# Interleaved dequantisation passes, one bend of three tiles on VectorE, re-placed weight steps, turned tokens in two banks, last roots by ScalarE

### What does this kernel compute?

```python
# x: (8, 256, 512); 32 heads of 16; hidden width 1792; absmax: one float per 64 weights
def attn(x):
    q, k, v = (x @ W.T + b for each)                    # split into 32 heads
    scores = einsum('bhqd,bhkd->bhqk', q, k) / sqrt(16)  # causal
    return softmax(scores) @ v @ Wo.T + bo
def dequant_nf4(q, absmax, shape):
    w = NF4_CODE[q.reshape(-1)]                          # a table of 16 values
    return (w.reshape(-1, 64) * absmax[:, None]).reshape(shape)
def ffn(x):
    g, u = x @ Wg.T, x @ Wu.T                            # Wg, Wu, Wd by dequant_nf4
    return (silu(g) * u) @ Wd.T
x = layernorm(x + attn(x))
x = layernorm(x + ffn(x))
```

### Which lines change?

The steps of ScalarE are interleaved: between the passes of unit u stand the first bends of unit u+1, each bend with a semaphore of its own. For units 10, 13 and 16 (tiles 5, 8 and 11) the bend of chain b is done by VectorE in two passes (`line`, `fold`). Both lists of `FILLS` are new. The transposed tokens are put into two PSUM banks of two 128-blocks each and copied out by two instructions. The inverse roots of the second layer norm, done by GpSimd before, are now a Sqrt on ScalarE and a reciprocal on VectorE.

```diff
--- before.py
+++ after.py
@@ -45,7 +45,8 @@
 UNITS += [(tile, n * TILE // 2, TILE // 2) for tile in range(1, HALVED) for n in range(2)]
 UNITS += [(tile, 0, TILE) for tile in range(HALVED, MT - 1)]
 UNITS += [(MT - 1, n * D, D) for n in range(3)]
-BENT_BY_DVE = ()
+BENT_BY_DVE = (10, 13, 16)
+BENDS = ("a", 0), ("b", 0), ("a", 1), ("a", 2), ("a", 3)
 SIDES = 3
 LOADED = 3
 HELD = 1, 4
@@ -78,20 +79,21 @@
         self.side = sb("side", [P, SIDES, TILE], F32)
         self.codes_loaded = [sem(f"codes_loaded{u}") for u in range(len(UNITS))]
         self.scales_loaded = [sem(f"scales_loaded{u}") for u in range(len(UNITS))]
-        self.bent, self.clamped, self.joined, self.scaled = sem("bent"), sem("clamped"), sem("joined"), sem("scaled")
+        self.bent = {(chain, n): sem(f"bent_{chain}{n}") for chain, n in BENDS}
+        self.clamped, self.joined, self.scaled = sem("clamped"), sem("joined"), sem("scaled")
         self.lined, self.folded = sem("lined"), sem("folded")
 
     def act_steps(self):
-        return [(u, chain, n) for u in range(len(UNITS))
-                for chain, n in (("a", 0), ("b", 0), ("a", 1), ("a", 2), ("a", 3))
-                if chain == "a" or u not in BENT_BY_DVE]
+
+        steps = [(0, "a", 0), (0, "b", 0)]
+        for u in range(len(UNITS)):
+            steps += [(u, "a", 1), (u + 1, "a", 0), (u, "a", 2), (u + 1, "b", 0), (u, "a", 3)]
+        return [(u, chain, n) for u, chain, n in steps
+                if u < len(UNITS) and (chain == "a" or u not in BENT_BY_DVE)]
 
     def dve_steps(self):
         return [(u, step) for u in range(len(UNITS))
                 for step in (("line", "fold") if u in BENT_BY_DVE else ()) + ("clamp", "join", "scale")]
-
-    def bends(self, u, chain, n):
-        return self.act_steps().index((u, chain, n)) + 1
 
     def place(self, u):
         tile, start, width = UNITS[u]
@@ -126,30 +128,33 @@
                 tile, start, width = UNITS[u]
                 act.wait_ge(self.joined, last_unit(tile - SIDES, start + width) + 1)
             if chain == "b":
-                act.wait_ge(self.bent, self.bends(u, "a", 0))
+                act.wait_ge(self.bent["a", 0], u + 1)
             of = self.place(u).bitcast(I32)
         else:
-            act.wait_ge(self.bent, self.bends(u, chain, n - 1))
+            act.wait_ge(self.bent[chain, n - 1], u + 1)
             of = to
-        self.nc.scalar.activation(to, of, ACT.Prelu, bias=bias, scale=scale, alpha=slope).then_inc(self.bent, 1)
+        self.nc.scalar.activation(to, of, ACT.Prelu, bias=bias, scale=scale, alpha=slope).then_inc(
+            self.bent[chain, n], 1)
 
     def dve_step(self, dve, u, step):
         to, aside = self.place(u), self.aside(u)
         scale, bias, slope = CHAIN_B[0]
         folds = sum(of <= u for of in BENT_BY_DVE)
         if step == "line":
-            dve.wait_ge(self.bent, self.bends(u, "a", 0))
+            dve.wait_ge(self.bent["a", 0], u + 1)
             self.nc.vector.tensor_scalar(to, to.bitcast(I32), scale, bias, ALU.mult, ALU.add).then_inc(self.lined, 1)
         elif step == "fold":
             dve.wait_ge(self.lined, folds)
             self.nc.vector.scalar_tensor_tensor(to, to, slope, to, ALU.mult, ALU.max).then_inc(self.folded, 1)
         elif step == "clamp":
-            dve.wait_ge(self.bent, self.bends(u, "a", len(CHAIN_A) - 1))
+            dve.wait_ge(self.bent["a", len(CHAIN_A) - 1], u + 1)
             self.nc.vector.tensor_scalar(aside, aside, *CLAMP, ALU.max, ALU.min).then_inc(self.clamped, 1)
         elif step == "join":
             dve.wait_ge(self.clamped, u + 1)
             if u in BENT_BY_DVE:
                 dve.wait_ge(self.folded, folds)
+            else:
+                dve.wait_ge(self.bent["b", 0], u + 1 - folds)
             self.nc.vector.scalar_tensor_tensor(to, to, FLOOR, aside, ALU.max, ALU.add).then_inc(self.joined, 1)
         else:
             dve.wait_ge(self.joined, u + 1)
@@ -160,11 +165,11 @@
 
 FILLS = {
     'act': [
-        25, 6, 6, 6, 4, 1, 1, 1, 6, 2, 1, 2, 3, 2, 5, 2, 6, 2, 2, 5, 1, 13, 2, 1,
+        23, 6, 6, 7, 3, 0, 2, 1, 6, 2, 1, 0, 7, 0, 4, 2, 5, 4, 4, 2, 15, 2, 0, 0,
     ],
     'dve': [
-        0, 0, 0, 0, 1, 0, 0, 0, 0, 1, 0, 0, 0, 0, 0, 0, 0, 0, 0, 0, 0, 0, 0, 6, 0, 0, 0, 3, 0, 0, 0, 0, 6, 0,
-        0, 1, 1, 0, 0, 1, 2, 1, 3, 0, 4, 0, 5, 2, 0, 3, 4, 1, 2, 4, 0, 8, 2, 2,
+        0, 0, 0, 0, 0, 1, 0, 0, 1, 1, 0, 0, 0, 0, 0, 0, 0, 0, 1, 0, 0, 0, 1, 3, 0, 0, 0, 3, 0, 0, 0, 0, 5, 0,
+        0, 1, 0, 0, 2, 1, 1, 1, 4, 0, 3, 4, 2, 1, 5, 1, 4, 5, 2, 3, 6, 1, 1, 5,
     ],
 }
 KEYED = ("q", 0), ("q", 1), ("q", 2), ("q", 3), ("k", 0), ("q", 4), ("k", 1), ("q", 5), ("k", 2), ("q", 6), ("k", 3), \
@@ -261,8 +266,8 @@
         st_done, exp_done, cleared, pv_done = sem("st_done"), sem("exp_done"), sem("cleared"), sem("pv_done")
         inverted, at_done = sem("inverted"), sem("at_done")
         o_done, bo_added, z_done = sem("o_done"), sem("bo_added"), sem("z_done")
-        stats_done, moments_done, root_step, rs_done, x1_done = (sem("stats_done"), sem("moments_done"),
-                                                                 sem("root_step"), sem("rs_done"), sem("x1_done"))
+        stats_done, moments_done, root_step, root_done, rs_done, x1_done = (sem("stats_done"), sem("moments_done"),
+                                                                 sem("root_step"), sem("root_done"), sem("rs_done"), sem("x1_done"))
         newton, xt_done, xt_copied = sem("newton"), sem("xt_done"), sem("xt_copied")
         gate_done, up_done, silu_done, hid_done = sem("gate_done"), sem("up_done"), sem("silu_done"), sem("hid_done")
         down_done, added, stored = sem("down_done"), sem("added"), sem("stored")
@@ -377,7 +382,7 @@
                 nc.gpsimd.tensor_tensor(y[:, t], y[:, t], bo[:], ALU.add).then_inc(bo_added, 1)
             for i in range(3, QUADS):
                 clear_future(i)
-            for n in range(2 * QT):
+            for n in range(QT):
                 root(n)
 
         @block.scalar
@@ -392,9 +397,11 @@
                 nc.scalar.activation(pt[:, i % 3], quad, ACT.Exp, scale=HD ** -0.5).then_inc(exp_done, 1)
             for t in range(QT):
                 fill()
-                act.wait_ge(xt_done, t + 1)
-                nc.scalar.activation(xt[:, :, t * P:(t + 1) * P], ps_x[t][:].rearrange("p (k n) -> p k n", k=KT),
-                                     ACT.Copy).then_inc(xt_copied, 1)
+                for half, bank in enumerate((ps_x[t], ps_o[t])):
+                    act.wait_ge(xt_done, 2 * t + half + 1)
+                    nc.scalar.activation(xt[:, 2 * half:2 * half + 2, t * P:(t + 1) * P],
+                                         bank[:, 0:2 * P].rearrange("p (k n) -> p k n", k=2),
+                                         ACT.Copy).then_inc(xt_copied, 1)
             for j in range(MT):
                 fill()
                 act.wait_ge(gate_done, j + 1)
@@ -402,6 +409,10 @@
                     act.wait_ge(hid_done, j - 1)
                 nc.scalar.activation(silu_g[:, j % 2], gate_up_bank(j)[:, 0, 0:L], ACT.Silu).then_inc(silu_done, 1)
             fill()
+            for n in range(QT, 2 * QT):
+                act.wait_ge(moments_done, n + 1)
+                nc.scalar.activation(rs[:, 0, n:n + 1], moments[:, n, 1:2], ACT.Sqrt, bias=consts[:, 0:1],
+                                     scale=1.0).then_inc(root_done, 1)
 
         @block.vector
         def _(dve):
@@ -484,6 +495,9 @@
 
             def normalise(n):
                 root, negative, factor, inverse = (rs[:, k, n:n + 1] for k in range(1, 5))
+                if n >= QT:
+                    dve.wait_ge(root_done, n - QT + 1)
+                    nc.vector.reciprocal(root, rs[:, 0, n:n + 1]).then_inc(rs_done, 1)
                 dve.wait_ge(rs_done, n + 1)
                 dve.wait_ge(newton, 3 * n + 1)
                 nc.vector.scalar_tensor_tensor(factor, root, negative, root, ALU.mult, ALU.mult).then_inc(newton, 1)
@@ -687,16 +701,20 @@
 
             def turn_tokens(t):
                 pe.wait_ge(x1_done, t + 1)
-                for k in range(KT):
-                    done = nc.tensor.transpose(ps_x[t][:, k * P:(k + 1) * P], y[:, t, k * P:(k + 1) * P], ident[:])
-                done.then_inc(xt_done, 1)
-
-            def gate_up(j, cols=slice(0, L), last=True):
+                for half, bank in enumerate((ps_x[t], ps_o[t])):
+                    for k in range(2):
+                        column = (2 * half + k) * P
+                        done = nc.tensor.transpose(bank[:, k * P:(k + 1) * P], y[:, t, column:column + P], ident[:])
+                    done.then_inc(xt_done, 1)
+
+            def gate_up(j, cols=slice(0, L), last=True, copied=None):
                 if j >= 2:
                     pe.wait_ge(hid_done, j - 1)
                 for matrix, done_sem in ((0, gate_done), (1, up_done)):
                     pe.wait_ge(deq.scaled, last_unit(j, (matrix + 1) * D) + 1)
```

(8 more changed lines are left out.)

### What did one profiled run look like?

The page is one execution under the profiler, slowest core; times in us unless marked ns, Lnnn a source line. Parts: engine busy times, 40 slices in busy tenths (PEclk is TensorE's granted clock), DMA queues, the critical chain, the costliest instruction groups (busy, mean ns, idle before and its releaser), DMA issues.

```text
span 168.4 us, 2646 instructions; the slowest of 8 cores (163.7 to 168.4 us)
## 1 busy us (share of the span) xinstructions
PE 146.9 (87%) x1032; PEld 103.6 (61%) x1032; DVE 119.1 (71%) x164; ACT 124.2 (74%) x131; POOL 22.7 (13%) x44
## 2 busy tenths in 40 slices
PE   7999999999895999785997899999999699399940
PEld 7877787554564655235975487676777387177630
DVE  5337796889899888777999818858565619805572
ACT  3069999999995787996999559999999859920000
POOL 8300000240840243311000000000000000000021
PEclk9999999999998799999999789999999999879997
DMA  5999989999999950068466530541505000000011
GB/s 39 304 281 308 352 257 338 306 385 313 305 277 351 338 217 11 0 216 348 159 191 227 204 153 4 185 127 61 187 14 173 0 4 0 2 0 0 0 62 62
DMA packets 8795, 28.48 MB, mean 169 GB/s; under 512 B 1104, under 2 KB 1872, under 8 KB 8528
## 3 DMA queue, kind: packets, MB, share of 16 engines
q1 hardware_dynamic: 8784, 28.32, 52.2%
HBM read 27.79 MB, written 0.52 MB: 168 GB/s over the span
## 4 chain that ended last, share of the span: by engine, by line
PE 46%; DVE 31%; issue 6%; ACT 6%; DMA 4%; POOL 4%; SPq 1%; POOLq 0%; DVEq 0%; ACTq 0%
PE ps_s L701 16%; PE ps_o L709 11%; DVE red L426 8%; PE ps_s L627 7%; ACT side L134 4%; DMA wqk<-w_qk 4%; DVE w_a L153 3%; DVE side L148 3%; DVE w_a L157 3%; PE ps_o L673 3%; POOL pt L369 2%; PE ps_x L606 2%; PE ps_o L614 2%; DVE stats L469 2%; ACT pt L392 2%
## 5 line engine op out<-in xcount | busy, mean ns | idle before, releaser
L134 ACT ACTIVATE side<-side 128x1536 f32<-128x1536 f32 (+3 forms) x63 | 66.2, 1050 | 1.0
L148 DVE TENSOR_SCALAR side<-side 128x1536 f32<-128x1536 f32 (+3 forms) x21 | 15.8, 750 | 16.6 <-ACT side L134 16.6
L701 PE MATMUL ps_s<-xt,w_a 128*128 128x256 f32 (+1 forms) x144 | 26.7, 342 | 0.7 <-ACT xt L396 0.7
L701 PEld LDWEIGHTS ps_s<-xt,w_a 128*128 128x128 f32 x144 | 23.4, 197 | 5.9 <-issue 2.9
L369 POOL TENSOR_SCALAR_AFFINE_SELECT pt<-pt 128x512 f32<-128x512 f32 x16 | 12.5, 801 | 48.4 <-ACT pt L392 48.4
L134 ACT ACTIVATE side<-w_a 128x768 f32<-128x768 int32 (+2 forms) x12 | 11.2, 936 | 7.8 <-DMA w_a<-q_codes 7.8
L426 DVE TENSOR_REDUCE red<-ps_s 128x12 f32<-128x1536 f32 x8 | 14.0, 1755 | 2.7 <-PE ps_s L640 2.7
L709 PE MATMUL ps_o<-w_a,hid 128*128 128x512 f32 x28 | 14.0, 623 | 1.9 <-DVE hid L563 1.9
L403 ACT ACTIVATE silu_g<-ps_s 128x256 f32<-128x256 f32 x14 | 5.2, 374 | 13.9 <-PE ps_s L701 13.9
L392 ACT ACTIVATE pt<-ps_s 128x1536 f32<-128x1536 f32 x8 | 11.6, 1450 | 4.9 <-PE ps_s L627 4.8
L701 PE MATMUL ps_s<-xt,w_c 128*128 128x256 f32 x64 | 14.5, 379 | 0.0
(11 more groups left out here) (83 smaller groups left out, 223.1 us busy)
## 6 DMA issues: line engine op xcount, KB each, us to landing
scales<-absmax SPq DMA_DIRECT2D x9, 768.0 KB, 4.5
w_c<-q_codes SPq DMA_DIRECT2D x4, 768.0 KB, 13.8
w_a<-q_codes SPq DMA_DIRECT2D x7, 384.0 KB, 14.2
scales<-absmax SPq DMA_DIRECT2D x7, 384.0 KB, 15.9
w_a<-q_codes SPq DMA_DIRECT2D x3, 768.0 KB, 23.1
wqk<-w_qk SPq DMA_DIRECT2D x7, 256.0 KB, 8.1
w_d<-q_codes SPq DMA_DIRECT2D x2, 768.0 KB, 7.1
wv<-w_t SPq DMA_DIRECT2D x1, 1024.0 KB, 12.4
```

The source lines that it names most:

```text
L134: self.nc.scalar.activation(to, of, ACT.Prelu, bias=bias, scale=scale, alpha=slope).then_inc(self.bent, 1)
L148: self.nc.vector.tensor_scalar(aside, aside, *CLAMP, ALU.max, ALU.min).then_inc(self.clamped, 1)
L701: done = nc.tensor.matmul(gate_up_bank(j)[:, matrix, cols], slots(j)[:, start:start + P], xt[:, k, cols], start=k == 0, stop=k == KT - 1)
```

### How long did it take before?

| | us |
|---|---|
| time before, 2 runs | 170.1 and 181.08 |
| the profiled execution's own time | 170.34 |
| its span (slowest core) | 168.4 |
| spans of the 8 cores | 163.7 to 168.4 |
| TensorE busy | 146.9 (87%) |
| ScalarE busy | 124.2 (74%) |
| VectorE busy | 119.1 (71%) |
| GpSimd busy | 22.7 (13%) |

### Did it help?

The edit cost 3.4% of the run time.

The kernel became slower: the ratio of its time to that of the kernel before is 1.0338, 95% interval 1.0288 to 1.0388. The profiled execution took 174.22 us, with spans of 168.4 to 172.2 us, against 170.34 us and 163.7 to 168.4 us before. The plain medians (175.37 us of 11 runs, 173.05 us of 10) hold some disturbed runs of either kernel, which the ratio leaves out.

The account below looks back on a forecast made before the run. In the feed-forward stage weight dequantisation fills ScalarE and TensorE waits for hidden tiles. Head +1.5, late stage -6, tail -0.4, and 1 us more for unbroken TensorE: 170.3 - 5.9 = 164.4 us, between 160.0 and 168.6 us.

Parts of the forecast that it names:

- The late stage: Late feed-forward: ScalarE ends its weight work 7 to 10 us earlier, so TensorE's late waits go nearly whole, winning 6 us.
- The head: Start of feed-forward: one wait of some 3.3 us for the first hidden tile, the second wait goes; loses about 1.5 us.
- The rival: Feed-forward: each bent tile holds TensorE by 2.7 us, clock falls, late waits stay; about 174 us; slower by over 2%: 0.08.
- The clock as a term: Feed-forward: low clock, about 1.5 us of the late 6 us; 1 us more won by TensorE running without a break.
- The interleaving: ScalarE, late feed-forward: removes dependent-pass gaps, 1.57 us start to start against 1.39; 3 to 4 us over ten tiles.
- The tail: End of the kernel: the shorter root wins about 0.4 us.

### Why was the prediction wrong?

It was forecast that the change makes the kernel faster, 164.4 us. It made it 3.4% slower.

**The main cause.** TensorE waits for hidden tiles, because VectorE and ScalarE, which work in program order, have weight steps placed ahead of the hidden tile or the silu that TensorE needs next. With the change it waits 10.8 us in three places (3.17, 4.30 and 3.34 us), against 6.0 us before (10.8 and 6.0 are medians of the cores), and behind most of these waits it goes on at half clock for a while. With only the steps of the feed-forward stage placed anew, and all else of the change kept, the kernel took 157.3 us and TensorE waited for no hidden tile; the same with the three bends back on ScalarE took 158.3 us. In the medians of the eight cores, in one profiled execution of either kernel, the change lost 6.2 us in the feed-forward stage, 4.8 us of them in waits, and won 3.6 us in the rest of the kernel. With only a clamp and a join moved behind the seventh hidden tile it took 169.0 us, which is the time before.

**The late stage, the step that failed.** The prediction took the late waits of 1.38 and 2.72 us, with their low clock, as the price of a ScalarE with too much work: relieved by 4.4 us of bends and 3 to 4 us of shorter gaps, it would let them go nearly whole, 6 us. The relief came; ScalarE works 6.1 us less in all. The waits did not go. One of 4.30 us stands at the seventh hidden tile and one of 3.34 us at the tenth; with the slow matmuls behind them they cost 11.7 us on the slowest core, where the two late waits before, with theirs, had cost 6.0. The sum of an engine's work does not decide here, but what stands ahead of each instruction. In the new lists 15 passes stand ahead of the silu of the eleventh tile, and six steps of VectorE ahead of the hidden tile of the tenth, among them two clamps, each of which needs ScalarE's last pass of its tile. Those numbers stood in the diff, and the prediction laid end to end only the steps ahead of the first hidden tile. Timeline after, at the tenth hidden tile:

```profile
135.46 0.38 ACT L410 ACTIVATE silu_g<-ps_s 128x256 f32<-128x256 f32 x1 [2.04 <-PE ps_s L719]
...
138.15 2.00 ACT L136 ACTIVATE side<-side 128x1536 f32<-128x1536 f32 x2
...
139.66 0.96 DVE L151 TENSOR_SCALAR side<-side 128x1536 f32<-128x1536 f32 x1 [2.83 <-ACT side L136]
...
145.18 0.42 DVE L577 TENSOR_TENSOR hid<-ps_s,silu_g 128x256 f32<-128x256 f32 x1
...
145.66 3.47 PE L727 MATMUL ps_o<-w_c,hid 128*128 128x512 f32 x4 [3.34 <-DVE hid L577]
```

The silu that this hidden tile needs is done at 135.8 us, and TensorE's up product at about 137 us. The hidden tile comes 8 us later. VectorE stands idle for 2.83 us of that, waiting for a clamp's input, and then does the clamp, join and scale of one tile and two steps of the next. ScalarE, whose pass the clamp waits for, had itself been idle for 2.04 us ahead of the silu: only two passes stood there, and the 15 came behind it.

**The head.** The forecast was one wait of some 3.3 us for the first hidden tile in place of the 1.92 us at the second, with much the same share of the clock behind either, and a loss of 1.5 us. The wait was right (3.17 us), and so was its reason. The clock behind it was undersized for the slowest core: in the chain that ended last, the four matmuls behind the wait take 3.78 us and the next 16 4.49 us. At full clock they take 1.98 and 3.45 us, so this costs 2.8 us. Before, 2.70 and 4.43 us had cost 1.7 us. So the head lost 2.4 us there. On the other cores the clock costs 1.5 to 1.7 us behind this wait, and nothing on two of them. Undoing the head wait alone, though, won only about 1.5 us (173.9 us): a wait of 2.7 us turned up three tiles later.

**The clock as a term.** With the steps placed anew, and so without waits, the feed-forward stage takes 71.6 us on all cores. After, it takes 88.1 us in the median, of which 10.8 us are waits; the 5.7 us left are nearly all matmuls at the lower clock. Before, the same difference (81.9 less 71.6 less 6.0) leaves 4.3 us, 0.3 us of it the longer copy of the turned tokens. In these two executions a microsecond of waiting thus cost half to two thirds of a microsecond more behind it in the median, and over the cores of the kernel after 0.4 to 0.7.

**The rival** that the prediction named had each bent tile hold TensorE by its 2.7 us while the late waits stay, about 174 us. The time was met, but not by that: with the bends alone taken out the kernel took 174.8 us, the first wait shrank by 2.7 us and the later ones grew by 3.2 us.

**The interleaving** was counted as a gain, and it shortens a pass: in the trace after, two passes that don't need each other start 1.37 us apart (at 109.53 and 110.90 us), where before a pass that needed the one ahead of it started up to 1.57 us after it. The Trainium skill, "ScalarE: Activation LUTs", section "What ACT_TABLE_LOAD costs", has ScalarE instructions in a row overlap by about 93 ns; 1.47 us of one pass less 1.37 us agrees. But the last pass of a tile comes later by the next tile's passes in between, and with these lists VectorE waits for it. With the old order and the new lists the kernel took 171.8 us, some 3 us less than with both. Whether interleaving pays once the places fit was not run.

**Attention**, for which nothing was forecast, gained 2.9 us, of which 0.9 us went back with the old order of passes and none when the bends went back to ScalarE. The rest lies with the steps placed anew there, by exclusion alone. **The tail** gained 0.7 us instead of 0.4: the root now takes two instructions that follow the moments at once, with the table loaded long before.

```profile
160.12 1.28 ACT L414 ACT_TABLE_LOAD   x1
...
164.84 0.30 ACT L414 ACTIVATE rs<-moments,consts 128x1 f32<-128x1 f32 x1 [3.43 <-DVE moments L492]
...
165.16 0.16 DVE L500 RECIPROCAL rs<-rs 128x1 f32<-128x1 f32 x1 [0.17 <-ACT rs L414]
```

Settled is that new places for the steps remove all three waits, with the bends on either engine. In the lists of the change the bends only shift waiting, and the interleaving adds 1.6 us of it. How the new lists would do in the kernel before was not measured.

### What carries over to other kernels?

Where background work is woven by a fixed list into engines that work in program order, price each entry, not the total: lay the steps ahead of the next instruction that another engine needs end to end, and ask of each step what it waits for itself. An engine relieved of work moves nothing if the late instruction stands behind a step whose input is late. A change that alters the length or the order of the steps needs its list laid out anew.

### What did the runs show of the hardware?

- Waits of the same length cost different times on different cores: all eight cores of the kernel after have waits of 3.17, 4.30 and 3.34 us, and the stage took 86.5 to 90.2 us on them. Without waits it took 71.6 us on all eight.
- The clock did not always fall behind a wait, and the length of the wait alone doesn't set what it costs. Four matmuls behind a wait, which take 1.98 us at full clock, took over the eight cores: 1.98 us behind 1.34 us (two steps moved) and 1.38 us (kernel before); 2.44 to 2.86 us behind 1.92 us (six cores of the kernel before) and 1.98 to 3.40 us behind 1.95 us (bends taken out); 1.98 to 3.78 us behind 3.17 us and 2.70 to 3.78 us behind 4.30 us (kernel after); 3.78 us on every core behind 5.52 us (bends taken out). Behind one and the same wait of 3.34 us they took 3.02 to 3.64 us in the kernel after and 1.98 to 3.49 us in the one with two steps moved.
- VectorE's first bend pass reads int32 and writes float32 in 0.95 us, the time of a clamp of the same size that reads float32.
